# Cross attention of a decoder layer: parts of the row maxima ahead of DVE's other work, a fourth operand buffer, two pairs of loads in flight

## The diff under test

`parts` is called right after the maxima of its second sequence, ahead of `add_attention`, `divide` and `statistics`. There are four operand buffers: the fourth `qst` lies over `xT`, which phase 2 is done with by then, the fourth `kst` over `qkv`. GpSimd's loads wait for the buffer four groups back and, besides, for the pair issued two before, and the bias additions are spread between the pairs. The ones rows of the two later buffers are written by two transfers of SyncE from the first buffer's rows, and the memsets of the other two stand with the early fills. Warm-up matmuls ahead of the first shifted product are five where there were eight. `AHEAD` is 4, as `JP` was in its place.

```diff
@@ -41,7 +41,8 @@
     JA = 2
     NA = B // JA
-    NBUF = 3
+    NBUF = 4
+    AHEAD = 4
     RING = 8
@@ -117,6 +118,7 @@

         xs = sb("xs", [P, B, D])
+        xT_at = nc.sbuf_base
         xT = sb("xT", [P, TOK])
@@ -132,16 +134,16 @@
                   "qres", "qmid", "qlo", "ctxTp", "ctxT", "zkp", "kf", "khi", "kres", "kmid", "klo", "vp", "v_ready",
                   "ap", "amax", "mhi", "mres", "mmid", "mlo", "mTp", "mT", "bp", "expd", "avp", "avs",
-                  "ones_rows", "set", "tavp", "rden", "avn", "t2p", "t2", "fcp", "x2", "stat3", "mean3",
+                  "ones_rows", "ones_in", "set", "tavp", "rden", "avn", "t2p", "t2", "fcp", "x2", "stat3", "mean3",
                   "xb2", "std3", "xn3", "h_kept", "hTp", "hT", "lgp", "lgT", "lgtp", "lg", "r_step", "oh", "rankp",
                   "escore", "sc_ready", "pos", "rows", "scat", "etile", "gup", "silu", "act", "downp", "x3", "tTp",
                   "tT", "tgup", "tsilu", "tact", "tyd", "ty", "res_add", "res_out"):
             s[n] = sem(n)
         x_in = [sem(f"x_in{i}") for i in range(2)]
         c_in = [sem(f"c_in{i}") for i in range(2)]
-        parts_in = [sem(f"parts_in{i}") for i in range(NBUF)]
+        parts_in = [sem(f"parts_in{k}") for k in range(2)]
         early_in = [sem(f"early_in{i}") for i in range(2)]
-        m_in = [sem(f"m_in{i}") for i in range(NBUF)]
+        m_in = [sem(f"m_in{i}") for i in range(2)]
         q_sent = [[sem(f"q_sent{par}_{hf}") for hf in range(2)] for par in range(2)]
@@ -211,6 +213,7 @@


+        qkv_at = nc.sbuf_base
         qkv = [sb(f"qkv{i}", [P, JP, 3 * D]) for i in range(2)]
@@ -589,12 +592,6 @@
                     p.tensor_tensor(kpart[par][hf][:, 2], res_k[hf][:], kpart[par][hf][:, 1], ALU.subtract).then_inc(s["klo"], 1)

-            p.wait_ge(s["filled"], 16)
-            p.memset(mpart[:], 0.0).then_inc(s["ones_rows"], 1)
-            for k in range(NBUF - 1):
-                p.wait_ge(s["ones_rows"], k + 1)
-                p.memset(kst[k][ROWS:SHIFT_ROWS], 1.0).then_inc(s["ones_rows"], 1)
-            p.wait_ge(s["ones_rows"], NBUF)
             loop2(p, body)
@@ -605,6 +602,8 @@
         qst = [place(f"qst{i}", [SHIFT_ROWS, HEADS, GT], BF16) for i, place in enumerate(stage)]
         kst = [place(f"kst{i}", [SHIFT_ROWS, HEADS, JK], BF16) for i, place in enumerate(stage)]
+        qst.append(nc.alloc_sbuf_tensor_at("qst3", [SHIFT_ROWS, HEADS, GT], BF16, offset=xT_at))
+        kst.append(nc.alloc_sbuf_tensor_at("kst3", [SHIFT_ROWS, HEADS, JK], BF16, offset=qkv_at))
         PROBS = 6
@@ -617,6 +616,7 @@

         LOADS = 16 * (len(Q_PART) + len(K_PART))
+        HALF_LOADS = LOADS // 2

@@ -624,26 +624,32 @@
         def loads(g):

-            return ((g // 2 - 2) // NBUF + 1) * LOADS
+            return (g // 2 - 1) * HALF_LOADS

         def shifts(g):

-            return ((g // 2 // NBUF) * 2 + g % 2 + 1) * (16 * JA)
+            return (g // 2 + 1) * (16 * JA)

         def load(eng, group, i):

             r = group % NBUF
-            landed = early_in[group] if group < 2 else parts_in[r]
+            landed = early_in[group] if group < 2 else parts_in[i % 2]
             eng.dma_start(qst[r][i:ROWS:len(Q_PART)], qparts[group, Q_PART[i]]).then_inc(landed, 16)
             eng.dma_start(kst[r][i:ROWS:len(K_PART)], kparts[group, K_PART[i]]).then_inc(landed, 16)

         def sp_phase3(sp):
             for g in range(NA):
+                if g == 1:
+                    all_sent(sp, NG // 2)
+                    sp.wait_ge(s["vp"], NG)
+                    sp.wait_ge(s["ones_rows"], 3)
+                    for k in range(2, NBUF):
+                        sp.dma_start(kst[k][ROWS:SHIFT_ROWS], kst[0][ROWS:SHIFT_ROWS]).then_inc(s["ones_in"], 16)
                 sp.wait_ge(s["mT"], g + 1)
                 for j in range(JA):
                     at = j * (PARTS + 1) * HEADS
                     r, c = home(g, j)
-                    sp.dma_start(qst[r][ROWS:SHIFT_ROWS, :, c * S:(c + 1) * S], mT[g % 2][at:at + PARTS * HEADS]).then_inc(m_in[r], 16)
+                    sp.dma_start(qst[r][ROWS:SHIFT_ROWS, :, c * S:(c + 1) * S], mT[g % 2][at:at + PARTS * HEADS]).then_inc(m_in[g % 2], 16)

@@ -658,7 +664,8 @@
                     pe.wait_ge(early_in[b // JP], LOADS)
                 if u == 0 and b % JP == 0 and b >= 2 * JP:
-                    pe.wait_ge(parts_in[r], loads(b // JA))
+                    for k in range(2):
+                        pe.wait_ge(parts_in[k], loads(b // JA))
                 if n >= 2:
@@ -671,8 +678,9 @@
                 if g > 0:
                     pe.wait_ge(s["mT"], g)
-                if 2 * g - 5 >= 0:
-                    pe.wait_ge(s["x2"], 2 * g - 4)
+                b = g * JA + JA - AHEAD
+                if b >= 3:
+                    pe.wait_ge(s["x2"], b - 2)
                 pe.transpose(bank[7][:, MT].bitcast(BF16), mpart[:].rearrange("p j a h -> p (j a h)"),
@@ -681,9 +689,9 @@
                 r, t = home(g, b % JA)
                 if u == 0 and b % JA == 0:
-                    if g == 2 * (NBUF - 1):
-                        pe.wait_ge(s["ones_rows"], 1 + NBUF)
-                    pe.wait_ge(m_in[r], shifts(g))
+                    if g == 4:
+                        pe.wait_ge(s["ones_in"], 32)
+                    pe.wait_ge(m_in[g % 2], shifts(g))
                 if n >= 2:
@@ -715,7 +723,7 @@
                 if b > 0:
                     pe.wait_ge(s["x2"], b)
-                pe.wait_ge(s["mT"], min((b + 2) // JA + 2, NA))
+                pe.wait_ge(s["mT"], min((b + 2 + AHEAD) // JA, NA))
                 for k in range(2):
@@ -726,15 +734,15 @@
                 i.then_inc(s["fcp"], 1)

-            pe.wait_ge(s["ones_rows"], NBUF)
+            pe.wait_ge(s["ones_rows"], 3)
             pe.wait_ge(s["weights_in"], 16 * len(LATE))
             pe.wait_ge(s["v_ready"], 2 * NG)
-            for b in range(JP):
+            for b in range(AHEAD):
                 for u in range(len(UNITS)):
                     scores(b, u)
-                if b == 2:
-                    turn_shift(0)
-            for _ in range(8):
+                if b >= JA and b % JA == 0:
+                    turn_shift(b // JA - 1)
+            for _ in range(5):
                 pe.matmul(bank[AV_BANK[0]][:, 0:2 * P], ident[:], fcw[:].rearrange("p k f -> p (k f)"), start=True, stop=True)
@@ -742,10 +750,10 @@
                     for k in range(4):
                         attend(4 * (b - 1) + k)
-                if u != 1 and b + JP < B:
-                    scores(b + JP, (0, None, 1, 2)[u])
-                if u == 0 and b % JA == 0 and b // JA + 1 < NA:
-                    turn_shift(b // JA + 1)
+                if u != 1 and b + AHEAD < B:
+                    scores(b + AHEAD, (0, None, 1, 2)[u])
+                if u == 0 and b % JA == 0 and (b + AHEAD) // JA - 1 < NA:
+                    turn_shift((b + AHEAD) // JA - 1)
                 if u == 2 and b >= 2:
@@ -803,23 +811,23 @@

             v.wait_ge(s["ones_rows"], 1)
-            for b in range(JP):
+            for b in range(AHEAD):
                 for u in range(len(UNITS)):
                     maxima(b, u)
                 if b % JA == JA - 1:
                     parts(b // JA)
             for b in range(B):
                 for u in range(len(UNITS)):
-                    if b + JP < B:
-                        maxima(b + JP, u)
+                    if b + AHEAD < B:
+                        maxima(b + AHEAD, u)
+                if b % JA == JA - 1 and b + AHEAD < B:
+                    parts((b + AHEAD) // JA)
                 if b >= 2:
                     add_attention(b - 2)
                 if b >= 1:
                     divide(b - 1)
                 if b >= 2:
                     statistics(b - 2)
-                if b % JA == JA - 1 and b + JP < B:
-                    parts((b + JP) // JA)
             add_attention(B - 2)
@@ -831,7 +839,7 @@
                 a.wait_ge(s["mTp"], g + 1)
                 if g >= 2:
-                    a.wait_ge(m_in[home(g - 2, 0)[0]], shifts(g - 2))
+                    a.wait_ge(m_in[g % 2], shifts(g - 2))
                 a.copy(mT[g % 2][:], bank[7][:, MT].bitcast(BF16)).then_inc(s["mT"], 1)
@@ -853,12 +861,13 @@
                 a.copy(avnT[:], bank[7][:, 0:2 * P]).then_inc(s["t2"], 1)

-            copy_shift(0)
+            for g in range(AHEAD // JA - 1):
+                copy_shift(g)
             for n in range(STEPS):
                 b, u = n // 4, n % 4
                 exponentials(n)
-                if u == 0 and b % JA == 0 and b // JA + 1 < NA:
-                    copy_shift(b // JA + 1)
+                if u == 0 and b % JA == 0 and (b + AHEAD) // JA - 1 < NA:
+                    copy_shift((b + AHEAD) // JA - 1)
                 if u == 1 and b >= 1:
@@ -877,16 +886,15 @@
             all_sent(p, NG // 2)
             p.wait_ge(s["vp"], NG)
-            p.wait_ge(s["xb2"], JA)
```

(16 more changed lines are left out.)

## The program it belongs to

```python
x = x + attention(layernorm(x), Wq, bq, Wk, bk, Wv, bv, Wo, bo, m)      # phase 1
# phases 2 and 3; x: (32, 128, 128), ctx: (32, 77, 128), 16 heads of 8
def feature_map(x, fm_w, fm_b):
    z = einsum('nshd,ed->nshe', x, fm_w) + fm_b
    return concatenate([exp(z), exp(-z)], axis=-1)                       # 16 features
v, k, q = feature_map(ctx), feature_map(ctx), feature_map(layernorm(x))
scores = einsum('nqhd,nkhd->nhqk', q, k) / sqrt(128)
out = einsum('nhql,nlhd->nqhd', softmax(scores, axis=-1), v)
x = x + out.reshape(N, S, 256) @ fc_w.T + fc_b
x = x + ffn(layernorm(x))                                                # phase 4, 16 experts
```

## Baseline

| what | value |
|---|---|
| median of 3 runs | 587.72 us (586.9 to 588.31) |
| the profiled execution, its time | 582.73 us |
| its span in the trace | 580.9 us |
| mean granted TensorE clock | 0.879 of full |
| PE busy | 451.1 us (78%) |
| DVE busy | 306.8 us (53%) |
| ACT busy | 270.8 us (47%) |
| POOL busy | 222.5 us (38%) |

### Profiler output for the unedited kernel

How to read it: one execution, slowest core, us unless ns; L and a number is a source line. 1 busy time by engine, 2 the same in 40 slices (tenths; PEclk the granted TensorE clock), 3 DMA queues, 4 the chain that set the end, 5 groups by cost and what they waited for, 6 DMA issues and landing times.

```text
span 580.9 us, 11022 instructions
## 1 busy us (share of the span) xinstructions
PE 451.1 (78%) x3793; PEld 334.9 (58%) x3794; DVE 306.8 (53%) x890; ACT 270.8 (47%) x610; POOL 222.5 (38%) x293
## 2 busy tenths in 40 slices
PE   0378888877776488888788887895989996999950
PEld 0255666644443267777678776772445665777740
DVE  5366878552666754455555545336395322445433
ACT  0445656437775335555465555562574221334320
POOL 3122342173886473150550600002103772566650
PEclk9998999997888787777887778796999998999995
DMA  4750000001899946551743700000003212677829
GB/s 92 223 217 1 1 0 0 2 0 45 232 267 267 277 118 152 113 136 43 178 110 72 175 6 3 6 2 2 0 1 110 69 56 62 178 210 246 250 73 284
DMA packets 52985, 62.12 MB, mean 107 GB/s; under 512 B 8360, under 2 KB 49608, under 8 KB 51272
## 3 DMA queue, kind: packets, MB, share of 16 engines
q1 hardware_dynamic: 41160, 37.80, 23.0%
q0 software_dynamic: 4864, 20.43, 14.0%
q10 hardware_dynamic: 6912, 3.25, 2.3%
HBM read 40.34 MB, written 20.73 MB: 105 GB/s over the span
## 4 chain that ended last, share of the span: by engine, by line
PE 48%; DVE 14%; issue 9%; DMA 9%; ACT 7%; POOL 6%; SPq 5%; ACTq 1%; DVEq 0%; POOLq 0%
PE bank L702 6%; PE bank L691 5%; POOL sorted_in L1184 5%; DMA qst<-mT 4%; PE bank L726 3%; PE bank L665 3%; PE bank L1274 3%; PE bank L413 3%; PE bank L711 3%; PE bank L1275 2%; PE bank L392 2%; DMA kparts<-kpart 2%; PE bank L720 2%; PE bank L1204 2%; PE bank L437 1%
## 5 line engine op out<-in xcount | busy, mean ns | idle before, releaser
L841 ACT ACTIVATE prob<-bank 77x512 f32<-77x512 f32 x128 | 74.7, 594 | 48.4 <-PE bank L691 47.5
L769 DVE TENSOR_REDUCE mx<-bank 128x5 f32<-128x385 f32 (+1 forms) x96 | 55.4, 581 | 54.7 <-PE bank L665 52.8
L691 PE MATMUL bank<-qst,kst 99*77 99x128 bf16 x512 | 59.9, 250 | 8.3 <-DMA qst<-mT 8.0
L1189 POOL DMA_INDIRECT routed<-t_y,t_no x48 | 46.5, 968 | 31.9 <-DVE t_y L1058 27.3
L691 PEld LDWEIGHTS bank<-qst,kst 99*77 99x77 bf16 x512 | 46.7, 137 | 19.0 <-DMA qst<-mT 9.2
L665 PE MATMUL bank<-kst,qst 96*128 96x77 bf16 x512 | 41.6, 227 | 7.9 <-DVE mx L769 4.3
L1184 POOL DMA_INDIRECT sorted_in<-h_rows,pos_s x32 | 31.1, 972 | 40.0 <-issue 40.0
L637 POOL DMA_DIRECT2D qst<-qparts x36 | 17.9, 496 | 73.1 <-PE bank L691 72.8
L380 POOL TENSOR_TENSOR qkv<-qkv,rn 128x256 f32<-128x256 f32 x32 | 19.1, 628 | 67.0 <-DVE rn L298 67.0
L702 PE MATMUL bank<-prob,vals 77*17 77x128 f32 x1024 | 40.7, 308 | 0.0
L665 PEld LDWEIGHTS bank<-kst,qst 96*128 96x128 bf16 x512 | 32.9, 116 | 9.9 <-DVE mx L769 6.4
(11 more groups left out here) (179 smaller groups left out, 1080.5 us busy)
## 6 DMA issues: line engine op xcount, KB each, us to landing
qst<-qparts POOLq DMA_DIRECT2D x36, 256.0 KB, 6.0
t_w<-in_expert_w SPq DMA_DIRECT2D x48, 192.0 KB, 3.1
qparts<-qpart SPq DMA_DIRECT2D x16, 384.0 KB, 8.3
kst<-kparts POOLq DMA_DIRECT2D x36, 154.0 KB, 6.4
kparts<-kpart SPq DMA_DIRECT2D x16, 231.0 KB, 8.4
sorted_in<-fill SPq DMA_DIRECT2D x1, 3168.0 KB, 10.5
t_row<-sorted_in ACTq DMA_DIRECT2D x48, 66.0 KB, 3.7
qst<-qparts SPq DMA_DIRECT2D x12, 256.0 KB, 7.0
```

The costliest lines, as they stand in the source:

```text
L691: i = pe.matmul(bank[2 + n % 2][0:KEYS, c * S:(c + 1) * S], kst[r][0:SHIFT_ROWS, h, t * KEYS:(t + 1) * KEYS], qst[r][0:SHIFT_ROWS, h, t * ...
L769: v.tensor_reduce(mx[:, b % JA, h0:h1], bank[n % 2][:, 0:(h1 - h0) * KEYS].rearrange("p (h k) -> p h k", k=KEYS), AX.X, ALU.max, negate=Tr ...
L841: a.activation(prob[n % PROBS][:].rearrange("p c t -> p (c t)"), bank[2 + n % 2][0:KEYS], ACT.Exp, scale=SCORE_SCALE).then_inc(s["expd"], 1)
L1189: p.indirect_dma_start(out=routed, out_offset=bass.IndirectOffsetOnAxis(ap=t_no[r][:].bitcast(U32), axis=0), in_=t_y[r][:], in_offset=None ...
```

## Expected

TensorE was taken to set the pace where the change acts. The sum was 587.7 - 20 (turns) - 5 (shift transfer) - 1 (warm-ups) + 6 (clock), or 568 us, 8 times in 10 between 560 and 580.

## On the chip

Run time went down by 8.8%.

The changed kernel takes 535.28 us (median of 10 runs, 531.32 to 537.89) against 587.3 us before (10 runs, 583.4 to 588.42). The ratio is 0.912, with a 95% interval of 0.909 to 0.915. The profiled execution after took 530.88 us with a span of 528.7 us, where before it had 582.73 and 580.9 us; either is a little faster than the ten runs of its kernel.

The account below looks back on a forecast made before the run.

Parts of the forecast that it names:

- the clock: TensorE without pauses may be granted 0.76 instead of 0.79 over some 150 us, giving back about 6 us.
- Less idle time at the turn: With the parts first in VectorE's order, TensorE saves 1.4 us per turn, over 14 turns of the loop 20 us.
- the shift transfers: At TensorE's shifted product, the 12 KB transfer starts earlier behind two pairs of loads, saving 5 of 8.0 us waited.
- The turn then waits for the addition: The turn still waits for the addition in bank 7, now behind the parts, to about 299.1 instead of 300.53.
- The three fewer warm-ups: Three fewer warm-ups give about 1 us; two transfers of ones cost SyncE about as much before the second shift.
- The loads: Two pairs in flight leave less ahead of the shift transfer, 5 us saved; the fourth buffer moves loads nobody waits for.
- The way to slower: Shift transfers of 9.7 us outlast a shrunken pair of sequences; fourteen 2 us exposures, 6 us clock: about 590 us, 0.08 slower.

## Looking back

### Why the prediction was wrong

The forecast was 568 us, between 560 and 580; it took 535.28 us. The direction and the place were right, the size was not.

Two words are used below. The turn is TensorE's transpose of the parts of the row maxima, once for two sequences, and 14 of them in the loop of shifted products are counted here; the shift transfer sends the turned parts to the operand buffer, and the next shifted product waits for it.

- **The main cause of the outcome** is the place of the parts of the maxima in VectorE's order. In the kernel before they came too late for TensorE at 10 of 14 turns, mostly by 1.9 us, and at the other four it had just waited for the shift transfer. The pauses cost twice: as idle time, and by the clock, which fell to half for 3.4 or 6.8 us behind them (windows of 1 us: 1.00 in the pause, 0.50 from 1 to 2 us after it). Moving the parts alone took the kernel from 585.0 to 546.4 us; with all else of the change kept and the parts put back it took 577.4 us, where the whole change took 535.3 us.
- **The step that failed is the clock.** The prediction took a TensorE without pauses to be granted less, 0.76 instead of 0.79, and charged 6 us. The trace after shows 1.00 instead of 0.81 through the loop, and the same 2,266 matmuls take 121.06 us instead of 152.20 us: 31 us gained, an error of 37 us in one term. It read an average over 20 us (17.64 us busy, clock 0.79) as if much work had caused the low clock. Finer windows show the order of events in the kernel before: full clock during the pause, a fall within 1.6 us after it, and in the whole loop no fall without one (13 falls, 68 us at half). Filling the pauses with useless matmuls, with the parts left late, brought the clock from 0.82 to 1.00 and the time from 577.4 to 554.8 us. In that loop the other matmuls were 31.7 us shorter (150.1 to 118.4), less 4.4 us by which the fillers and what was left of waits overran the pauses, so that the loop fell by 27.3 us. Some 4 us of that were lost outside the loop for a reason not looked into. So of the 42 us that the early parts are worth in the changed kernel, 22.7 us came back by filling alone; the other 19.5 us need the earlier parts.
- **Less idle time at the turn: right in mechanism, with the sum too high.** The prediction had 1.4 us saved at each of 14 turns, 20 us, and 5 us at the shift transfers. But the row that it read has only 10 waits at the turn, 17.4 us in all, so 20 us could not come out of them. Measured, the waits at the turn fell by 9.9 us (17.4 to 7.5) and those for the shift transfer by all 8.0 us; idle time in the loop fell by 18.3 us in all. The two kinds of pauses had alternated and shared one loss: without the shift waits and with the parts late, the turns alone waited 25.8 us, 14 times. From there the early parts save 18.3 us, 1.3 us a turn, near the 1.4 of the prediction; but then nothing is left to be added for the shift transfers. This term was 7 us too high and hid a part of the error of the clock.
- **The turn then waits for the addition: right.** In the trace after, one turn begins at 265.44 us, behind the addition that ends at 265.29 us, with 0.68 us of idle time left; all such waits are 6.8 us.
- **The three fewer warm-ups: right.** They took 5.54 us before the change and 4.50 us after it, 1.0 us less.
- **The loads.** With two pairs in flight the waits for the shift transfer went from 8.0 us to none, but the limit itself is worth some 3 to 4 us: with six pairs in flight and all else of the change the kernel took 538.7 us. Everything of the change other than the order gives 7.5 us when the parts are late (577.4 us against 585.0 us) and 11 to 13 us when they are early (535.3 against 546.4 us; ratios to the kernel before of 0.912 and 0.934). What the fourth buffer and the ones rows by transfer each give of that was not taken apart.
- **The way to slower** named transfers that no longer fit into a shorter pair of sequences. It exists: in the kernel before with filled pauses the shift waits rose from 8.0 to 15.9 us, at 9.0 to 9.4 us a transfer. In the changed kernel there was none of them. With four buffers and six pairs in flight there was one, of 5.6 us, so the limit of two pairs alone is not what kept them away.

### What to carry to other kernels

Read the granted clock in windows of 1 us around a recurring pause before charging or crediting it: an average over several pauses can't say whether work or idle time sets it. In a loop that TensorE bounds, a short recurring wait can be worth more than twice its idle time (here 49.4 us for 18.3 us), so what releases TensorE goes first in the other engine's order, ahead of what nobody waits for yet. Count the waits of a row before multiplying by the turns of a loop. Two kinds of waits that alternate on one engine are one loss, and removing the smaller alone gives little (here 1.8 us of the loop for 8.0 us of waits).

### What the runs showed of the hardware

- Pauses of 1.6 to 2.1 us, 10 to 14 us apart, were enough to lower the granted clock in the kernel before: it fell to 0.50 within 1.6 us after work began again and stayed there for 3.4 or 6.8 us. Not every such pause did: one of 1.48 us in that kernel, one of 1.81 us with the parts put back and one of 1.72 us with the pauses filled were followed by none. What decides between them was not found out.
- Pauses of 0.4 to 1.0 us at the same place, some 8.4 us apart in the changed kernel (13 waits, 6.8 us), left it at 1.00. In the kernel before, one of 0.95 us that came 1.6 us behind another of 0.64 us was followed by a fall.
- The fall can come while TensorE still waits: with six pairs in flight the clock fell 4.3 us into a wait of 5.6 us and stayed at 0.50 for 10.2 us, and in the kernel before with filled pauses it fell 0.4 and 0.7 us ahead of the end of waits of 3.3 and 1.7 us.
- TensorE held 1.00 through 149.4 us with 145.86 us busy. On one core no limit by the amount of work showed in this loop.
- Matmuls that nobody reads, put into a wait whose cause was left in place, shortened a kernel by 22.7 us where they fit the pause (27.5 us in place of 25.8 us), and by only 3 us where other pauses remained and slowed the fillers themselves (36.3 us in place of 17.4 us).
